# An inverse transform split by the parity of the bin: half of its products on TensorE, its two halves put together on VectorE

## The chip, the cores and the metric

The kernel runs on the 8 cores of one Trainium2 chip. The 32 sequences of the input are split over the cores, four to each, and the cores exchange nothing. The metric is the device time of the slowest core in microseconds (us), the median of several runs. TensorE is PE in the views (PEld is its loading of weights), VectorE is DVE, ScalarE is ACT, GpSimd is POOL, and SyncE, which issues the transfers, is SP.

## The reference, cut to what matters

A decoder layer of three parts, each behind a layer norm and added to x. The change is in the first part, an attention by circular convolution; after it come a cross attention of 16 heads against a context, and a feed-forward part.

```python
def _L0_attn_ref(x, Wq, bq, Wk, bk, Wv, bv):
    ...
    query = unit_projection(jnp.einsum('bsd,ed->bse', x, Wq) + bq)
    keys = unit_projection(jnp.einsum('bsd,ed->bse', x, Wk) + bk)
    values = unit_projection(jnp.einsum('bsd,ed->bse', x, Wv) + bv)
    x_k = bind(keys, values)
    s = jnp.cumsum(x_k, axis=1)
    out = unbind(s, query)
    return out
...
x = x + _L0_attn_ref(_layernorm(x, axis=-1), ...)
x = x + _L0_xattn_ref(_layernorm(x, axis=-1), ctx_1024, ...)
x = x + _L0_ffn_ref(_layernorm(x, axis=-1), ...)
```

Here `unit_projection(f)` is the inverse transform of fft(f)/(|fft(f)| + 1e-8), `bind(a, b)` that of fft(a)·fft(b), and `unbind(s, a)` that of fft(s)·conj(fft(a)). x is (32, 256, 256) in float32.

## The kernel before, in words

Each core takes its four sequences (batches 0 to 3 in the code) one behind the other, but lets their steps overlap. A sequence is 256 rows by 256 columns, held as two tiles of 128 rows.

In the first part everything between the two transforms is done in the bins. Three weight matrices are multiplied by the transform's matrix once (`fold`, and `fold_out` on ACT, L996, copies each product out of PSUM), so that one product gives a row's spectrum: 256 numbers, the real parts of bins 0 to 128 and then the imaginary parts of bins 1 to 127. Per batch the steps of the first part that matter here are:

- `cumsum` on PE (L640, L641) sums the bound spectra over the rows, once `bind` on POOL (L298, L299) has made them.
- `g_real`, `g_imag`, `g_real_sum`, `g_imag_sum` multiply the sums by the conjugate of the query's spectrum, into the tile `g_sb` (L355 to L372). The first three lie mostly on DVE and the last on POOL.
- `turn_g` on PE (L562) transposes g, and ACT copies it out (`gT`, L1055).
- `inverse` on PE (L587, called by `full_rows_times`) multiplies gT by the inverse transform's matrix `idft_sb`. For each of two row tiles it takes two chunks of 128 bins, and each of these four products streams 256 columns of `idft_sb` past 128 columns of weights from gT.
- `residual` on DVE (L1373) adds the result in PSUM to x, into the tile `x1`.
- `x1_stats` and `x1_moments` on DVE (L1342 to L1351), `inv_std` on POOL (L1772 to L1781), `h2_norm` on ACT (L1062; on DVE, L291, for batch 3), `turn_h2` on PE (L562) and `proj_q` on PE (L579) lead from x1 to the queries of the second part, which SP copies into `q_stack` (L458). `max_scores` on PE (L701) reads that stack, `maxima` on DVE (L1412) takes the largest score of each row.

Each engine runs a list of such calls that is written out by hand at the end of its block, the steps of the four batches mixed; each step waits on counting semaphores, and a table `BANK` says which PSUM bank each uses. Nothing is moved at run time: an instruction that waits holds up all that is behind it on its engine. On PE, `keep_warm` (L596) adds products whose result nobody reads.

Of the kernel before, what the change touches and what calls it, by code (L numbers as in the profile page):

```python
# [6 lines left out]
ALU = mybir.AluOpType  # L7
ACT = mybir.ActivationFunctionType
# [6 lines left out]
P = 128  # L15
# [3 lines left out]
D = 256  # L19
H = 16  # L20
DH = D // H
ST = S // P
DC = D // P
# [19 lines left out]
BANK = {  # L43
    "fold": (0, 4, 2),
    "turn_h": (5, 7, 6, 3),
    "spec_q": (5, 5, 7, 6),
    "cumsum": (2, 6, 3, 2),
    "turn_g": (1, 3, 7, 7),
    "inverse": (4, 5, 0, 6),
    "turn_h2": (1, 4, 2, 3),  # L50
    "proj_q": (6, 4, 3, 3),
# [28 lines left out]
def decoder_kernel(nc, x, ctx, attn_w, wq, wk, wv, wo, rows, columns, wr_t, wk_t, wv_t, dft, idft, squares, out):  # L80

    with ExitStack() as stack:
        def sb(name, shape, dt=F32):
            return stack.enter_context(nc.sbuf_tensor(name, list(shape), dt))

        def sem(name):
            return stack.enter_context(nc.semaphore(name))


        wf = sb("wf", [P, DC, 3, D])  # L90
        wq_sb = sb("wq_sb", [P, DC, D])
        wk_sb = sb("wk_sb", [P, DC, D])
        wv_sb = sb("wv_sb", [P, 2, DC, D], F32R)
        idft_sb = sb("idft_sb", [P, DC, D])
# [18 lines left out]
        x_sb = sb("x_sb", [P, B, ST, D])  # L113
# [14 lines left out]
        bound = sb("bound", [P, ST, D])  # L128
        unit_q = sb("unit_q", [P, ST, D])
        sums = sb("sums", [P, ST, D])  # L130
        g_odd = sb("g_odd", [P, ST, P])
        g_cross = sb("g_cross", [P, ST, D])
        g_sb = sb("g_sb", [P, ST, D])
        gT = sb("gT", [P, DC, S])
        x1 = sb("x1", [P, ST, D])
# [24 lines left out]
        def bank(i):  # L160
            return pairs[i // 2][:, 512 * (i % 2):512 * (i % 2 + 1)]

        def flat(a):
            return a.rearrange("p a n -> p (a n)")

        def cut(a, first, *shape):

            names = "abc"[:len(shape)]
            n = int(np.prod(shape))
            return a[:, first:first + n].rearrange(f"p ({' '.join(names)}) -> p {' '.join(names)}",  # L170
                                                   **dict(zip(names[1:], shape[1:])))
# [12 lines left out]
        wv_raw = cut(late, 0, DC, D)  # L184
# [22 lines left out]
        raw_in = [sem(f"raw_in{i}") for i in range(4)]  # L207
# [24 lines left out]
        cumsum_mm, sums_done = sem("cumsum_mm"), sem("sums_done")  # L232
        g_re_products, g_im_products, g_done = sem("g_re_products"), sem("g_im_products"), sem("g_done")
        g_turned, gT_done = sem("g_turned"), sem("gT_done")
        inverse_mm, x1_done, x1b_done = sem("inverse_mm"), sem("x1_done"), sem("x1b_done")
        h2_turned, h2T_done = sem("h2_turned"), sem("h2T_done")
        q_mm, qT_done, q_hi, q_lo, q_turned, o_set = (sem("q_mm"), sem("qT_done"), sem("q_hi"), sem("q_lo"),
                                                      sem("q_turned"), sem("o_set"))
# [21 lines left out]
        def ends(a):  # L260

            return a[:, :, 0:2 * P:P]

        def bins(a, half):

            return a[:, :, half * P + 1:(half + 1) * P]
# [5 lines left out]
        def need(eng, semaphore, count):  # L272

            if count > 0:
                eng.wait_ge(semaphore, count)
# [19 lines left out]
        def scale_spectrum(eng, to, a, factors_of, done):  # L295
            both = to[:].rearrange("p s (c n) -> p s c n", c=2)[:, :, :, 1:P]
            wide = factors_of[:, :, 1:P].unsqueeze(2).to_broadcast([P, ST, 2, P - 1])
            eng.tensor_tensor(both, a.rearrange("p s (c n) -> p s c n", c=2)[:, :, :, 1:P], wide, ALU.mult)  # L298
            eng.tensor_tensor(ends(to), ends(a), factors_of[:, :, 0:P + 1:P], ALU.mult).then_inc(done, 1)  # L299
# [44 lines left out]
        def unit(eng, b):  # L344
# [2 lines left out]
            eng.wait_ge(inv_done, b + 1)  # L347
            scale_spectrum(eng, unit_q, spec[:, :, 2], inv[:, :, 1], unit_q_done)

        def g_real(eng, b):  # L350

            need(eng, g_turned, b)
            eng.wait_ge(unit_q_done, b + 1)
            eng.wait_ge(sums_done, b + 1)
            eng.tensor_tensor(g_sb[:, :, 0:P + 1], sums[:, :, 0:P + 1], unit_q[:, :, 0:P + 1], ALU.mult)  # L355
            eng.tensor_tensor(g_odd[:, :, 1:P], bins(sums, 1), bins(unit_q, 1), ALU.mult).then_inc(g_re_products, 1)

        def g_real_sum(eng, b):
            eng.wait_ge(g_re_products, b + 1)
            eng.tensor_tensor(bins(g_sb, 0), bins(g_sb, 0), g_odd[:, :, 1:P], ALU.add).then_inc(g_done, 1)  # L360

        def g_imag(eng, b):

# [5 lines left out]

        def g_imag_sum(eng, b):  # L370
            eng.wait_ge(g_im_products, b + 1)
            eng.tensor_tensor(bins(g_sb, 1), bins(g_cross, 1), bins(g_cross, 0), ALU.subtract).then_inc(g_done, 1)  # L372

        def q_low(eng, b):
            eng.wait_ge(qT_done, b + 1)
# [50 lines left out]
        def _(sp):  # L426
            def load(dst, src, done):
                sp.dma_start(dst, src.rearrange("(c p) n -> p c n", p=P)).then_inc(done, 16)
# [10 lines left out]
                sp.dma_start(ident, squares[:, 2]).then_inc(consts_in, 16)  # L439

            def load_raw(i):
                load((wk_sb[:], wv_raw, idft_sb[:], wq_sb[:])[i], (wk, wv, idft, wq)[i], raw_in[i])

            def load_rows():
                sp.dma_start(vec[:], rows[0:2].partition_broadcast(P)).then_inc(rows_in, 16)
# [58 lines left out]
            load_aw(2)  # L504
            load_x(1)
            load_raw(0)
            load_rows()
            load_raw(1)
            load_x(3)
            load_raw(2)  # L510
            load_c(0)
            load_x(2)
# [36 lines left out]
        def _(pe):  # L549
            held = {}  # L550

            def take(banks, emptied, count):

                for wait in sorted({(held[i][0].name, held[i][1]): held[i] for i in banks if i in held}.items()):
                    pe.wait_ge(*wait[1])
                for i in banks:
                    held[i] = (emptied, count)
# [25 lines left out]
            def full_rows_times(to, left, right, done):  # L583

                for s in range(ST):
                    for c in range(DC):
                        last = pe.matmul(to[:, s * D:(s + 1) * D], left[:, c, s * P:(s + 1) * P], right[:, c],  # L587
                                         start=(s == 0 and c == 0), stop=(c == DC - 1), skip_group_check=True)
                last.then_inc(done, 1)
# [59 lines left out]
            def inverse(b):  # L649

                take((BANK["inverse"][b],), x1_done, b + 1)
                need(pe, raw_in[2], 16 if b == 0 else 0)
                pe.wait_ge(gT_done, b + 1)
                full_rows_times(bank(BANK["inverse"][b]), gT, idft_sb, inverse_mm)

            def turn_h2(b):
                take((BANK["turn_h2"][b],), h2T_done, b + 1)
# [165 lines left out]
            turn_g(0)  # L823
            spec_q(2)
            inverse(0)
            cumsum(1)
            keep_warm(3, 2)
# [5 lines left out]
            turn_g(1)  # L833
            proj_q(0)
            inverse(1)
            cumsum(2)
            keep_warm(3, 2)
# [9 lines left out]
            proj_q(1)  # L847
            max_scores(0, 3)
            inverse(2)
            keep_warm(3, 1)  # L850
            max_scores(0, 4)
# [135 lines left out]
        def _(act):  # L987
# [5 lines left out]

            def fold_out(i):
                act.wait_ge(wf_mm, i + 1)
                act.activation(wf[:, :, i], bank(BANK["fold"][i]).rearrange("p (c n) -> p c n", c=DC), ACT.Copy) \  # L996
                    .then_inc(wf_done, 1)

            def weight_high():
# [176 lines left out]

            exp_tables()
            fold_out(0)
            fold_out(1)
            h_turned_out(0)  # L1180
            weight_high()
            fold_out(2)
            spec_kv_out(0, 0)
            spec_kv_out(0, 1)
# [132 lines left out]
        def _(v):  # L1317
# [52 lines left out]
            def residual(b):  # L1370
                need(v, x1b_done, b)
                v.wait_ge(inverse_mm, b + 1)
                v.tensor_tensor(flat(x1[:]), x_sb[:, b].rearrange("p s n -> p (s n)"), bank(BANK["inverse"][b]), ALU.add) \  # L1373
                    .then_inc(x1_done, 1)

            def x1_stats(b):
                v.wait_ge(x1_done, b + 1)
# [210 lines left out]
            kv_imag(v, 1)  # L1588
            squares_added(1)
            g_real(v, 0)  # L1590
            g_imag(v, 0)
            g_real_sum(v, 0)
            k_low(1)
            kv_real(v, 1)
            log_kv(v, 1)
            kv_real_sum(v, 1)
            h_norm(v, 3)
            unit(v, 1)
            residual(0)
            x1_stats(0)  # L1600
            x1_moments(0)
            squares_added(2)
            g_real(v, 1)
            g_imag(v, 1)
            v_out(1)
            g_real_sum(v, 1)
            kv_real(v, 2)
            x1_plus_b1(v, 0)
# [4 lines left out]
            x1_moments(1)  # L1613
            q_low(v, 0)
            g_real(v, 2)
            g_real_sum(v, 2)
            k_low(2)
            kv_imag(v, 3)
# [134 lines left out]
        def _(pool):  # L1753
# [63 lines left out]
            bind(pool, 0)  # L1817
            inv_std(3, 0)
            g_imag_sum(pool, 0)
            kv_imag_sum(pool, 1)  # L1820
            bind(pool, 1)
            kv_imag(pool, 2)
            inv_std(0, 1)
            g_imag_sum(pool, 1)
            log_kv(pool, 2)
            kv_imag_sum(pool, 2)
            bind(pool, 2)
            stack_ones(2)
            inv_std(1, 1)
            g_imag(pool, 2)  # L1830
            g_imag_sum(pool, 2)
            q_low(pool, 1)
            inv_std(2, 1)
# [87 lines left out]
```

## Time and profile before

| | us |
|---|---|
| median of 3 runs | 177.59 |
| lowest of the runs | 177.14 |
| the profiled execution | 178.14 |
| its slowest core, first to last instruction | 175.4 |
| the other cores of that execution | 173.3 to 175.2 |
| PE, DVE, ACT, POOL busy | 155.6, 134.4, 112.2, 77.5 |

The views below are all of the slowest core, core 2. The profiled execution is 0.55 us above the median, and 2.7 us of its time lie outside the span that the views show. The granted clock of PE was 0.995 of its full speed over the span and 1.00 from 10.8 to 153 us.

### The profile page before, as it was taken

The page shows a single profiled execution, that of the slowest core. Times are in us where ns is not written, and L with a number is a line of the kernel's source. Part 1 is how long each engine was busy: PE and PEld are TensorE (multiplying, and loading weights), DVE is VectorE, ACT ScalarE, POOL GpSimd, SP SyncE. Part 2 cuts the span into 40 slices and gives each one's busy share as a digit, 9 for nine tenths or more (in the row PEclk, how much of TensorE's full clock was granted, in tenths as well). Part 3 has the DMA queues.
Part 4 walks back from the last instruction along what each step waited for, and adds up shares of the span by engine and source line. Part 5 has one row for each costly group of instructions (what it writes and reads, how often), then busy time and mean ns, then how long its engine had stood idle before and what let it go on. Part 6 is the DMA issues. An engine that isn't in the chain of part 4 may idle for free.

```text
span 175.2 us, 3273 instructions; the slowest of 8 cores (173.3 to 175.4 us)
## 1 busy us (share of the span) xinstructions
PE 155.6 (89%) x1074; PEld 112.0 (64%) x1074; DVE 134.4 (77%) x312; ACT 112.2 (64%) x173; POOL 77.5 (44%) x140
## 2 busy tenths in 40 slices
PE   0269999999999969999899999999899998899990
PEld 0148586667777557876567667665555677687870
DVE  1392528887867659999889499899799998989743
ACT  2002658969795685477658986987999967361320
POOL 4206350633858711679722313744427257675000
PEclk9999999999999999999999999999999999999998
DMA  4887109909901998840930899050000000010102
GB/s 101 223 212 218 72 0 144 217 6 147 212 0 30 139 133 122 132 47 15 141 38 11 127 121 120 4 179 17 0 15 0 0 6 0 0 60 2 60 26 94
DMA packets 13880, 13.97 MB, mean 80 GB/s; under 512 B 1384, under 2 KB 13096, under 8 KB 13864
## 3 DMA queue, kind: packets, MB, share of 16 engines
q1 hardware_dynamic: 13864, 13.78, 43.6%
q8 instruction: 8, 0.13, 0.3%
q14 instruction: 8, 0.07, 0.2%
HBM read 6.24 MB, written 1.05 MB: 42 GB/s over the span
## 4 chain that ended last, share of the span: by engine, by line
PE 63%; DVE 12%; ACT 8%; DMA 7%; issue 5%; POOL 2%; SPq 1%; DVEq 0%; ACTq 0%; POOLq 0%
PE banks L587 17%; PE banks L625 8%; PE banks L579 6%; PE banks L701 5%; PE banks L607 5%; PE banks L741 5%; DMA k_stack<-k_parts 4%; PE banks L562 4%; ACT probs L1112 4%; PE banks L788 3%; DMA spec<-in_attn_w 3%; PE banks L724 3%; PE banks L640 2%; DVE small_sb L1434 2%; PE banks L596 2%
## 5 line engine op out<-in xcount | busy, mean ns | idle before, releaser
L1412 DVE TENSOR_REDUCE neg_max<-banks 128x4 f32<-128x1024 f32 x32 | 37.8, 1217 | 5.6 <-PE banks L701 5.4
L1112 ACT ACTIVATE probs<-banks 128x1024 f32<-128x1024 f32 x32 | 31.3, 1029 | 5.5 <-PE banks L724 5.0
L741 PE MATMUL banks<-probs,v_sb 128*32 128x256 f32 x256 | 16.7, 384 | 0.0
L701 PE MATMUL banks<-k_stack,q_stack 48*128 48x256 f32 x128 | 13.3, 308 | 2.2 <-issue 1.6
L625 PE MATMUL banks<-wf,hT 128*128 128x512 f32 x32 | 14.5, 595 | 0.0
L701 PEld LDWEIGHTS banks<-k_stack,q_stack 48*128 48x128 f32 x128 | 9.2, 185 | 6.8 <-issue 4.6
L724 PE MATMUL banks<-q_stack,k_stack 51*128 51x256 f32 x128 | 13.3, 311 | 0.1
L724 PEld LDWEIGHTS banks<-q_stack,k_stack 51*128 51x128 f32 x128 | 9.1, 185 | 5.5 <-issue 2.5
L996 ACT ACTIVATE wf<-banks 128x512 f32<-128x512 f32 x3 | 1.8, 597 | 14.6 <-PE banks L607 14.6
L741 PEld LDWEIGHTS banks<-probs,v_sb 128*32 128x32 f32 x256 | 6.9, 109 | 6.0 <-issue 1.0
L1800 POOL TENSOR_TENSOR small_sb<-small_sb,eps_sb 128x2 f32<-128x2 f32 x12 | 3.7, 304 | 15.6 <-DVE small_sb L1442 15.6
L607 PE MATMUL banks<-sq,spec 128*128 128x256 f32 x24 | 8.5, 532 | 2.2 <-DVE spec L1331 2.2
L298 POOL TENSOR_TENSOR bound<-kv,inv 128x508 f32<-128x508 f32 x4 | 5.7, 1432 | 10.1 <-ACT inv L1045 9.3
L377 POOL TENSOR_TENSOR q_parts<-qT,q_parts 128x512 fp32r<-128x512 f32 x3 | 3.8, 1280 | 14.0 <-ACT q_parts L1072 13.9
L625 PEld LDWEIGHTS banks<-wf,hT 128*128 128x128 f32 x32 | 5.9, 190 | 6.0 <-issue 5.7
L1805 POOL TENSOR_TENSOR small_sb<-small_sb,half_neg 128x2 f32<-128x2 f32 x12 | 9.0, 747 | 1.5
L562 PE MATMUL banks<-ident_sb,h_sb 128*128 128x128 f32 x16 | 2.9, 310 | 7.2 <-DVE h_sb L291 7.2
L607 PEld LDWEIGHTS banks<-sq,spec 128*128 128x128 f32 x24 | 6.6, 279 | 4.1 <-issue 2.5
L1772 POOL TENSOR_TENSOR var_eps<-moments,eps_sb 128x2 f32<-128x2 f32 x8 | 2.5, 307 | 14.7 <-DVE moments L1351 14.7
L788 PE MATMUL banks<-h,spec 128*128 128x256 f32 x32 | 7.7, 384 | 0.7 <-DVE h L1541 0.7
L579 PE MATMUL banks<-h2T,wq_sb 128*128 128x256 f32 x32 | 7.9, 390 | 0.3 <-ACT h2T L1068 0.3
L587 PE MATMUL banks<-wo_sb,sq 128*128 128x256 f32 x32 | 7.7, 383 | 0.4 <-DVE sq L1485 0.4
(172 smaller groups left out, 403.5 us busy)
## 6 DMA issues: line engine op xcount, KB each, us to landing
k_stack<-k_parts SPq DMA_DIRECT2D x24, 128.0 KB, 4.9
q_stack<-q_parts SPq DMA_DIRECT2D x24, 128.0 KB, 4.9
x_sb<-in_x SPq DMA_DIRECT2D x4, 256.0 KB, 8.3
cT<-in_ctx SPq DMA_DIRECT2D x4, 256.0 KB, 6.4
out_rows<-x_sb SPq DMA_DIRECT2D x4, 256.0 KB, 2.1
spec<-in_attn_w SPq DMA_DIRECT2D x3, 256.0 KB, 5.8
ffn_rows<-in_rows SPq DMA_DIRECT2D x1, 512.0 KB, 5.9
sq<-in_dft SPq DMA_DIRECT2D x1, 256.0 KB, 4.5
```

The costliest lines, as they stand in the source:

```text
L562: last = pe.transpose(to[:, c * S + s * P:c * S + (s + 1) * P], source[:, s, c * P:(c + 1) * P], ident)
L579: last = pe.matmul(to[:, m * S:(m + 1) * S], weight[:, c, m * P:(m + 1) * P], right[:, c], start=(m == 0 and c == 0), stop=(c == DC - 1), ...
L587: last = pe.matmul(to[:, s * D:(s + 1) * D], left[:, c, s * P:(s + 1) * P], right[:, c], start=(s == 0 and c == 0), stop=(c == DC - 1), sk ...
L607: last = pe.matmul(to[:, c * D:(c + 1) * D], aw[:, i, e, c * P:(c + 1) * P], dft_sb[:, e], start=(c == 0 and e == 0), stop=(e == DC - 1), ...
L625: last = pe.matmul(to, hT[:, c, s * P:(s + 1) * P], wf[:, c, 0:2].rearrange("p i n -> p (i n)"), start=(c == 0), stop=(c == DC - 1), skip_ ...
L701: last = pe.matmul(to[:, 512 * c + s * S:512 * c + (s + 1) * S], q_stack[here, b % R, j, s * P:(s + 1) * P], k_stack[here, b % R, j], star ...
L724: last = pe.matmul(to[:, 512 * c + s * S:512 * c + (s + 1) * S], k_stack[here, b % R, j, s * P:(s + 1) * P], q_stack[here, b % R, j], star ...
L741: last = pe.matmul(to[2 * DH * j:2 * DH * (j + 1), (g % 2) * S:(g % 2 + 1) * S], v_sb[:, b % R, s, h], probs[:, h % 8, s], start=(s == 0), ...
L788: last = pe.matmul(to[:, m * S:(m + 1) * S], wkf_sb[:, c, m * P:(m + 1) * P], xk[:, c], start=(m == 0 and c == 0), stop=(c == DC - 1), ski ...
L1112: act.activation(probs[:, 2 * (j % 4):2 * (j % 4) + 2].rearrange("p h s n -> p (h s n)"), pairs[T_PAIR[b][j]][:], ACT.Exp, scale=SOFTMAX_S ...
L1412: v.tensor_reduce(neg_max[:, b % R, :, 2 * j:2 * j + 2].rearrange("p s c -> p c s"), pairs[N_PAIR[b][j]][:].rearrange("p (c s n) -> p c s ...
L1805: pool.tensor_tensor(f_rstd[:, n], f_var[:, n], half_neg[:], ALU.pow).then_inc(f_rstd_done[n], 1)
```

## The change

Even bins of a spectrum give a signal whose second half repeats the first, and odd bins one whose second half is the first with its sign turned. The changed kernel sorts the bins by parity. The rows of `idft_sb` are loaded two to a partition, so that its chunk 0 holds the even rows and chunk 1 the odd ones; `fold_out` writes the spectra's columns with the even bins ahead of the odd ones in each half; the four g steps work in that order and leave the 128 even numbers of g in the first half of `g_sb` and the odd ones in the second. `inverse` then makes four products of 128 columns each, the even and the odd part of the first half of a row, and `residual` puts them together in three instructions: x plus the even part into both halves of x1, then, behind a wait on a semaphore of its own engine, the odd part added to the first half and subtracted from the second.

The lists of calls and the table `BANK` are the same.

```diff
+        def add_bins(eng, half, parts, op):
+
+            first, second = (parts[:, :, P:D], parts[:, :, 0:P])
+            for odd, start in ((0, 1), (1, 0)):
+                here = slice(odd * (P // 2) + start, (odd + 1) * (P // 2))
+                at = odd * P + half * (P // 2)
+                last = eng.tensor_tensor(g_sb[:, :, at + start:at + P // 2], first[:, :, here], second[:, :, here], op)
+            last.then_inc(g_done, 1)
...
-            eng.tensor_tensor(g_sb[:, :, 0:P + 1], sums[:, :, 0:P + 1], unit_q[:, :, 0:P + 1], ALU.mult)
-            eng.tensor_tensor(g_odd[:, :, 1:P], bins(sums, 1), bins(unit_q, 1), ALU.mult).then_inc(g_re_products, 1)
+            eng.tensor_tensor(g_odd[:], sums[:], unit_q[:], ALU.mult)
+            eng.tensor_tensor(ends_by_parity(g_sb), ends(sums), ends(unit_q), ALU.mult).then_inc(g_re_products, 1)
...
-            eng.tensor_tensor(bins(g_sb, 0), bins(g_sb, 0), g_odd[:, :, 1:P], ALU.add).then_inc(g_done, 1)
+            add_bins(eng, 0, g_odd, ALU.add)
...
-            eng.tensor_tensor(bins(g_sb, 1), bins(g_cross, 1), bins(g_cross, 0), ALU.subtract).then_inc(g_done, 1)
+            add_bins(eng, 1, g_cross, ALU.subtract)
...
+                if i == 2:
+                    sp.dma_start(idft_sb[:], idft.rearrange("(p c) n -> p c n", c=DC)).then_inc(raw_in[i], 16)
...
-                full_rows_times(bank(BANK["inverse"][b]), gT, idft_sb, inverse_mm)
+                to = bank(BANK["inverse"][b])
+                for s in range(ST):
+                    for c in range(DC):
+                        last = pe.matmul(to[:, s * D + c * P:s * D + (c + 1) * P], gT[:, c, s * P:(s + 1) * P], idft_sb[:, c, 0:P],
+                                         start=(s == 0 and c == 0), stop=True, skip_group_check=True)
+                last.then_inc(inverse_mm, 1)
...
-                act.activation(wf[:, :, i], bank(BANK["fold"][i]).rearrange("p (c n) -> p c n", c=DC), ACT.Copy) \
+                act.activation(by_parity(wf[:, :, i]), fold_by_parity(bank(BANK["fold"][i])), ACT.Copy) \
...
-                v.tensor_tensor(flat(x1[:]), x_sb[:, b].rearrange("p s n -> p (s n)"), bank(BANK["inverse"][b]), ALU.add) \
-                    .then_inc(x1_done, 1)
+                halves = bank(BANK["inverse"][b]).rearrange("p (s c n) -> p s c n", s=ST, c=DC)
+                v.tensor_tensor(x1[:].rearrange("p s (c n) -> p s c n", c=DC), x_sb[:, b].rearrange("p s (c n) -> p s c n", c=DC),
+                                halves[:, :, 0].unsqueeze(2).to_broadcast([P, ST, DC, P]), ALU.add).then_inc(x1_even, 1)
+                v.wait_ge(x1_even, b + 1)
+                v.tensor_tensor(x1[:, :, 0:P], x1[:, :, 0:P], halves[:, :, 1], ALU.add)
+                v.tensor_tensor(x1[:, :, P:D], x1[:, :, P:D], halves[:, :, 1], ALU.subtract).then_inc(x1_done, 1)
```

The instructions of DVE around the residual of batch 0, with the semaphores that they wait for. Buffer numbers are left out, so x is the tile x1, and 128x4x127 is a shape. Before:

```order
L298 TENSOR_TENSOR unit_q<-spec,inv 128x4x127 [waits inv_done,spec_done,g_done]
L299 TENSOR_TENSOR unit_q<-spec,inv 128x4
L1373 TENSOR_TENSOR x<-x_sb,banks 128x512 [waits inverse_mm]
L1342 BN_STATS stats<-x 128x6 [waits x1_done]
L1342 BN_STATS stats<-x 128x6
L1349 MEMSET guard 128x1 [waits stats_done1]
L1351 BN_AGGR moments<-stats 128x2 x2
L1367 SCALAR_TENSOR_TENSOR mag<-sq 128x6x127 [waits log2_done,sq_done]
```

And the same place on DVE after the change:

```order
L306 TENSOR_TENSOR unit_q<-spec,inv 128x4x127 [waits inv_done,spec_done,g_done]
L307 TENSOR_TENSOR unit_q<-spec,inv 128x4
L1403 TENSOR_TENSOR x<-x_sb,banks 128x512 [waits inverse_mm]
L1406 TENSOR_TENSOR x<-x,banks 128x2x128 [waits x1_even]
L1407 TENSOR_TENSOR x<-x,banks 128x2x128
L1371 BN_STATS stats<-x 128x6 [waits x1_done]
L1371 BN_STATS stats<-x 128x6
L1378 MEMSET guard 128x1 [waits stats_done1]
L1380 BN_AGGR moments<-stats 128x2 x2
L1396 SCALAR_TENSOR_TENSOR mag<-sq 128x6x127 [waits log2_done,sq_done]
```

One instruction of 512 elements has become three, of 512, 256 and 256, ahead of the statistics and of batch 2's squares (`mag`); the same three stand at the other residuals.

PE around the inverse transform of batch 0, which sits between a product of batch 2 and the running sum of batch 1. Before:

```order
L625 MATMUL banks<-wf,hT 128x512 x4
L562 MATMUL banks<-ident_sb,g_sb 128x128 x4
L587 MATMUL banks<-wf,hT 128x256 x4
L587 MATMUL banks<-idft_sb,gT 128x256 x4
L640 MATMUL banks<-bound,tri 128x512
```

And after, on the same engine:

```order
L649 MATMUL banks<-wf,hT 128x512 x4
L586 MATMUL banks<-ident_sb,g_sb 128x128 x4
L611 MATMUL banks<-wf,hT 128x256 x4
L681 MATMUL banks<-idft_sb,gT 128x128 x4
L664 MATMUL banks<-bound,tri 128x512
```

Nothing changes places; four products have 128 columns in place of 256.

## Rows read from the trace of the kernel before

**Rows 1.** The page's part 4: shares of the chain that ended last, by engine.

```profile
PE 63%; DVE 12%; ACT 8%; DMA 7%; issue 5%; POOL 2%; SPq 1%; DVEq 0%; ACTq 0%; POOLq 0%
```

**Rows 2.** That chain in order of time: start, duration (us), what.

```profile
26.38 1.47 PE banks L570 x12
...
41.14 3.46 PE banks L587 x16
44.60 0.97 PE banks L640 x2
...
47.45 0.85 ACT mag L1030
...
51.71 1.97 PE banks L579 x8
53.67 1.73 PE banks L587 x8
...
87.62 1.92 PE banks L587 x8
```

**Rows 3.** DVE in time: start, us, line, form, count, [idle before it and releaser].

```profile
28.90 0.74 DVE L1402 TENSOR_TENSOR v_sb<-banks,vec 128x256 f32<-128x256 f32 x2
...
44.63 0.69 DVE L1373 TENSOR_TENSOR x<-x_sb,banks 128x512 f32<-128x512 f32 x1 [0.45 <-PE banks L587]
...
47.15 0.17 DVE L1368 TENSOR_SCALAR mag<-sq 128x12 f32<-128x12 f32 x1
...
55.51 0.69 DVE L1373 TENSOR_TENSOR x<-x_sb,banks 128x512 f32<-128x512 f32 x1 [1.03 <-PE banks L587]
...
70.31 0.69 DVE L1373 TENSOR_TENSOR x<-x_sb,banks 128x512 f32<-128x512 f32 x1 [0.20 <-PE banks L587]
71.03 0.75 DVE L1342 BATCH_NORM_STATS2 stats<-x 128x6 f32<-128x256 f32 x2
...
89.70 0.68 DVE L1373 TENSOR_TENSOR x<-x_sb,banks 128x512 f32<-128x512 f32 x1
...
92.96 0.74 DVE L291 TENSOR_SCALAR h<-x,moments,rstd 128x256 f32<-128x256 f32 x2
```

**Rows 4.** Groups by line and form: busy us, mean ns | idle before.

```profile
L587 PEld LDWEIGHTS banks<-idft_sb,gT 128*128 128x128 f32 x32 | 5.9, 190 | 1.0
...
L1088 ACT ACTIVATE o_sb<-banks 128x512 f32<-128x512 f32 x4 | 4.4, 1089 | 0.7 <-PE banks L674 0.7
...
L372 POOL TENSOR_TENSOR g_sb<-g_cross 128x254 f32<-128x254 f32 x4 | 3.0, 753 | 3.0 <-DVE g_cross L368 2.9
...
L360 DVE TENSOR_TENSOR g_sb<-g_sb,g_odd 128x254 f32<-128x254 f32 x4 | 1.8, 440 | 0.0
```

**Rows 5.** ACT and PE in time, where the folded weights are copied out.

```profile
17.37 0.60 ACT L996 ACTIVATE wf<-banks 128x512 f32<-128x512 f32 x1 [2.16 <-PE banks L607]
17.86 0.68 ACT L1008 ACTIVATE hT<-banks,one 128x512 f32<-128x512 f32 x1
...
18.89 3.60 PE L625 MATMUL banks<-wf,hT 128*128 128x512 f32 x8
```

**Rows 6.** POOL in time: the end of a bind, and a reciprocal root.

```profile
44.12 0.21 POOL L299 TENSOR_TENSOR bound<-kv,inv 128x4 f32<-128x4 f32 x1
...
92.03 0.70 POOL L1775 TENSOR_TENSOR rstd<-var_eps,half_neg 128x2 f32<-128x2 f32 x1
```

**Rows 7.** SP in time: the transfers of batch 0's queries are issued.

```profile
55.30 4.48 SPq L458 DMA_DIRECT2D q_stack<-q_parts  x6
```

**Rows 8.** PE in time, at its waits.

```profile
64.95 0.98 PE L701 MATMUL banks<-k_stack,q_stack 48*128 48x256 f32 x12 [1.46 <-issue]
...
75.16 0.63 PE L562 MATMUL banks<-ident_sb,h 128*128 128x128 f32 x4 [0.19 <-ACT h L1062]
...
85.65 0.63 PE L562 MATMUL banks<-ident_sb,g_sb 128*128 128x128 f32 x4 [0.56 <-DVE g_sb L360]
...
111.03 0.73 PE L701 MATMUL banks<-k_stack,q_stack 48*128 48x256 f32 x8 [0.30 <-DMA k_stack<-k_parts]
```

More of the change, by code:

```diff
@@ L130, in decoder_kernel @@
         sums = sb("sums", [P, ST, D])
-        g_odd = sb("g_odd", [P, ST, P])
+        g_odd = sb("g_odd", [P, ST, D])
         g_cross = sb("g_cross", [P, ST, D])
@@ L234, in decoder_kernel @@
         g_turned, gT_done = sem("g_turned"), sem("gT_done")
-        inverse_mm, x1_done, x1b_done = sem("inverse_mm"), sem("x1_done"), sem("x1b_done")
+        inverse_mm, x1_even, x1_done, x1b_done = sem("inverse_mm"), sem("x1_even"), sem("x1_done"), sem("x1b_done")
         h2_turned, h2T_done = sem("h2_turned"), sem("h2T_done")
@@ L262, in ends, with by_parity, fold_by_parity @@
             return a[:, :, 0:2 * P:P]
+        def by_parity(a):
+            return a.rearrange("p c (half odd n) -> p c half odd n", half=2, odd=2)
+        def fold_by_parity(a):
+            return a.rearrange("p (c half n odd) -> p c half odd n", c=DC, half=2, odd=2)
         def bins(a, half):
@@ L348, in unit, with ends_by_parity @@
             scale_spectrum(eng, unit_q, spec[:, :, 2], inv[:, :, 1], unit_q_done)
+        def ends_by_parity(a):
+            return a[:, :, 0:P:P // 2]
+        def add_bins(eng, half, parts, op):
[5 more added lines that the diff above has]
+            last.then_inc(g_done, 1)
         def g_real(eng, b):
@@ L441, in load_raw @@
             def load_raw(i):
-                load((wk_sb[:], wv_raw, idft_sb[:], wq_sb[:])[i], (wk, wv, idft, wq)[i], raw_in[i])
+                if i == 2:
+                    sp.dma_start(idft_sb[:], idft.rearrange("(p c) n -> p c n", c=DC)).then_inc(raw_in[i], 16)
+                else:
+                    load((wk_sb[:], wv_raw, None, wq_sb[:])[i], (wk, wv, None, wq)[i], raw_in[i])
             def load_rows():
```

## The prediction, made before the changed kernel ran

> **What bounds the kernel now.** I read the chain of waits first. It runs 63% on PE and 12% on DVE [rows 1], and the inverse transforms lie on it: the one of batch 0 is the second half of the stretch at 41.14, that of batch 1 stands at 53.67 with 1.73 us for its 8 records (each product shows as two), that of batch 3 at 87.62 with 1.92 [rows 2]; batch 2's reads the same. That alone says that whatever PE saves there comes off the time. A chain, though, names only what came last, so next I looked, in the time-ordered views of PE, DVE, ACT and POOL, at what comes just behind it at each inverse. The reader is to see there that DVE had next to no time to spare: it waited for the inverse 0.45, 1.03, 0.20 and 0 us ahead of its four residuals [rows 3]. From there a string of small steps on DVE, POOL and ACT leads to a wait of PE, as at 75.16, where PE waits 0.19 us for h2 [rows 8]. So the change makes a PE step shorter and the step right behind it longer, on a path where both count.
>
> **What PE saves.** Four products of 256 columns take 1.73 us. With 128 columns the streaming alone would take half, 0.87. But each record also loads 128 columns of weights. The nearest row for loads that set the pace is the value projection of L570, 12 records in 1.47 us, 0.1225 each [rows 2]; 8 of these are 0.98. The other end is the load's own duration, 190 ns [rows 4], were none of it hidden: 8 x 0.19 = 1.52. I take 0.98, since L570's loads have the same shape and run back to back as these would. PE saves 0.75 an inverse, bounds 0.21 and 0.87; 3.0 us in all.
>
> **What DVE pays.** The residual was one instruction of 0.69 us. It becomes one of the same size (0.69), a wait on DVE's own semaphore, and two instructions of 256 elements. Such a wait already stands behind the residual: it ends at 70.31 + 0.69 = 71.00 and its statistics start at 71.03, so 0.03. Two DVE instructions of 256 elements that read PSUM and one SBUF operand take 0.74 together, by L1402 at 28.90 [rows 3]. Sum 0.69 + 0.03 + 0.74 = 1.46, so +0.77 a batch. No row shows a read that repeats a stretch of PSUM; nothing makes it shorter than 0.69, and I take no extra.
>
> **Small edits.** Of the g steps, the product of 258 and 254 elements becomes one of 512 and one of 4: the same elements and the same count of instructions, taken as 0. Each sum of 254 elements becomes two of about 127. On DVE one took 0.44 [rows 4]; two take between the same and twice that, nearer the same, since elements don't grow: +0.1. On POOL 0.75 was one, and its smallest instruction here takes 0.21 [rows 6], so two are +0.2. For batches 0 to 2 the transposes of g wait behind other PE work. For batch 3 PE waits 0.56 us for DVE's sum at 85.65 [rows 8], so +0.1 counts there; without that cover it would be 4 x 0.1. The load of `idft_sb` moves the same bytes and is needed only in the stretch at 41.14 [rows 2]; it costs nothing, and if it came late, only the first inverse would wait.
>
> `fold_out` reads PSUM in steps of two elements. It has three instructions of 0.60; the second ends ahead of hT, which is done at 17.86 + 0.68 = 18.54 while PE takes it up only at 18.89 [rows 5], a slack of 0.35. The only row of an ACT copy of this size with a permuted pattern is L1088, 1.09 us [rows 4]: 0.49 more, of which 0.14 would get through. That row permutes its writes, not its reads, so I take 0 and keep 0.14 for the range. The Trainium skill (SBUF — State Buffer, section Door 1: The DMA port swizzle) says that PSUM is organised in lines of 8 bytes and that non-contiguous patterns there significantly slow matmuls; if ACT's reads suffered likewise, the estimate would be the L1088 end, and the sum 0.14 higher. No row of this trace shows a copy with such a read.
>
> **The path, batch by batch.**
>
> Batch 0. The inverse ends at 44.60 and would end at 43.85. On PE the next thing is the running sum of batch 1, which needs `bound`, done on POOL at 44.12 + 0.21 = 44.33 [rows 6]: PE can win at most 0.27 there. On DVE the residual starts 0.45 earlier at most (DVE was busy till then) and lasts 0.77 longer: it ends 0.32 later. Behind it on DVE are the statistics and the squares of batch 2 (L1368, done at 47.32), for which ACT's magnitudes at 47.45 wait. From there the chain runs on ACT to the h2T on which `proj_q` of batch 0 starts at 51.71 [rows 2]. Delay **+0.3**, PE's gain gone. The queries of batch 0 go out from 55.30 through six transfers [rows 7], and PE waits 1.46 us ahead of the first scores at 64.95 [rows 8]; I take that wait to be for those transfers, so the 0.3 stays.
>
> Batch 1. DVE had 1.03 us to spare: the residual starts 0.75 earlier, lasts 0.77 longer. **0**.
>
> Batch 2. DVE had 0.20 to spare, so the residual ends 0.77 - 0.20 = 0.57 later. Statistics, POOL's root, `h2_norm` and the transpose on PE at 75.16 follow one another; PE was already waiting there. **+0.6**, with PE's 0.75 spent in a longer wait.
>
> Batch 3. DVE had nothing to spare: +0.77. The root on POOL was done at 92.73 and `h2_norm` started on DVE at 92.96 [rows 3, 6], so 0.23 is slack: +0.54 at the transpose and at `proj_q`. Its queries and the keys queued behind them land last before the scores at 111.03, where PE waits 0.30 us for them [rows 8]. **+0.5**, and 0.1 from the sum of g.
>
> After 111 us nothing is changed; what follows moves as a whole. Sum 0.3 + 0 + 0.6 + 0.5 + 0.1 = **+1.5 us**. On the profiled execution, 178.14, that gives 179.6; that execution lies 0.55 above the median, so on the median of 177.59 I forecast **179.1**.
>
> **The rivals.**
>
> 1. PE is the bound and the others follow: its savings reach the end, 4 x 0.75 = 3.0, time 174.6 (174.1 with 0.87). For it: PE's share of the chain. Against it: the sums above find PE waiting behind three of four inverses. It decides if the strings behind the residuals have slack that the views hide. Chance 0.08.
>
> 2. Balance: the earlier end of the inverse pays for the longer residual in every batch, as in batch 1; time 177.6, and down to 176.6 if PE also keeps 0.27 of batch 0 and 0.75 of batch 1. For it: in batches 0 and 2 part of the residual's price is paid so already, and a shift may be used up in small waits between 76 and 111 us. Against it: PE's wait at 75.16 and DVE's zero at 89.70. Chance 0.27.
>
> 3. DVE bounds from the first residual on, and every added instruction counts with nothing won back: 4 x 0.77 + 4 x 0.1 + 0.14 = 3.6, time 181.2. For it: DVE's small waits. Against it: the 1.03 us ahead of batch 1's residual. Chance 0.10.
>
> 4. The products don't get shorter as they should, because loading weights bounds them: 0.21 saved in place of 0.75. Then the residual of batch 0 wins 0.21 in place of 0.45 and that of batch 1 0.21 in place of 0.75, +0.24 and +0.54; in batch 2 0.20 is won all the same. Time 179.1 + 0.8 = 179.9. Chance 0.05.
>
> **How the numbers follow.** The forecast has the remaining 0.50; its own range is 178.2 (one of the three delays used up, and some) to 180.2 (the other edits uncovered, 4 x 0.1 + 0.14, and PE's 0.21). The range that should hold 8 times in 10 takes in rivals 2 and 4 and the four residuals of rival 3 with the fold (3.1 + 0.14 = 3.2): 176.6 to 180.8. It leaves out rival 1 and the top of rival 3. A difference of 2%, 3.6 us, is about what a measurement of this kernel can tell from no change. Faster by that needs more than 3.0, the far end of rival 1: 0.03. Slower by that is most of rival 3: 0.08. Within 2%: 0.89.
>
> **What the profile of the changed kernel would show.** The inverses' 8 records in about 1.0 us; if 1.5, rival 4 holds. Three DVE instructions from start to end in 1.46 us at each residual, with DVE's wait ahead of them gone for batches 0, 2 and 3 and about 0.3 left for batch 1. PE's wait for h2 of batch 2 at about 1 us in place of 0.19. The first scores of batch 3 at about 112.4 in place of 111.0; if they stand at 111 or earlier, the delays were used up on the way and rival 2 holds. I'd be wrong above all if the wait at 64.95 is not for batch 0's queries, or if a string that I take as tight has slack.

## The result, and the profile after

The changed kernel takes 180.92 and 180.98 us, the kernel before 177.14, 177.59 and 178.49: a ratio of 1.0176, 95% interval 1.0132 to 1.0221, or some 3.1 us more. (Three more runs, 192.69 and 193.06 of the changed kernel and 193.84 of the kernel before, were disturbed by a lower clock on one die and are left out.) The forecast was 179.1, a ratio of 1.0085. So the sign was right and the size was half of what came.

The profiled execution took 180.92; its slowest core is core 4, while that of before was core 2. The cores of one execution do not start together: the queries' product of batch 0 starts at 50.24 to 51.71 on the eight cores of the kernel before. On the two cores shown the inverse of batch 0 starts at 42.71 before and 42.69 after, so their starts may be compared; for other pairs only the stretch from one instruction to another may.

The chain's shares, to be read against [rows 1]: PE has lost ten points, DVE has won eight.

```profile
PE 53%; DVE 20%; DMA 7%; ACT 7%; issue 7%; POOL 4%; SPq 1%; DVEq 0%; ACTq 0%; POOLq 0%
```

PE in time, with its waits in brackets, at the places of [rows 2, 8]; the first view is batch 1's inverse in the kernel before, the second the changed kernel:

```profile
53.51 1.89 PE L587 MATMUL banks<-idft_sb,gT 128*128 128x256 f32 x8
```

```profile
42.69 1.05 PE L681 MATMUL banks<-idft_sb,gT 128*128 128x128 f32 x8
44.45 1.10 PE L664 MATMUL banks<-bound,tri 128*128 128x512 f32 x2 [0.70 <-POOL bound L307]
...
51.95 1.97 PE L603 MATMUL banks<-h2T,wq_sb 128*128 128x256 f32 x8 [0.34 <-ACT h2T L1097]
53.75 1.05 PE L681 MATMUL banks<-idft_sb,gT 128*128 128x128 f32 x8
54.98 1.10 PE L664 MATMUL banks<-bound,tri 128*128 128x512 f32 x2 [0.18 <-POOL bound L307]
...
65.33 0.97 PE L730 MATMUL banks<-k_stack,q_stack 48*128 48x256 f32 x12 [2.02 <-issue]
...
68.59 1.16 PE L681 MATMUL banks<-idft_sb,gT 128*128 128x128 f32 x8
...
70.55 0.74 PE L730 MATMUL banks<-k_stack,q_stack 48*128 48x256 f32 x8 [0.47 <-DVE neg_max L1445]
...
72.01 0.50 PE L730 MATMUL banks<-k_stack,q_stack 48*128 48x256 f32 x4 [0.73 <-DVE x L1407]
...
76.04 0.63 PE L586 MATMUL banks<-ident_sb,h 128*128 128x128 f32 x4 [0.20 <-ACT h L1091]
...
87.83 0.63 PE L586 MATMUL banks<-ident_sb,g_sb 128*128 128x128 f32 x4 [1.84 <-DVE g_sb L368]
...
89.97 2.07 PE L681 MATMUL banks<-idft_sb,gT 128*128 128x128 f32 x8
...
114.71 0.74 PE L730 MATMUL banks<-k_stack,q_stack 48*128 48x256 f32 x8 [0.21 <-DMA k_stack<-k_parts]
```

The reader is to see three things. The inverse is shorter, as it should be: 1.05 for batch 1, where the same view of before has 1.89. Much of that time comes back as waits (0.70 behind batch 0's inverse, 0.18 behind batch 1's). And the delay of some 0.9 that stands at 76.04 (75.16 before) is 3.7 at the scores of batch 3 (111.03 before): most of what was not forecast comes between 76 and 95, and the row at 87.83 shows where it begins. PE waited 1.84 there, not 0.56, and then batch 3's inverse took 2.07 for 8 records that take 1.05 to 1.16 elsewhere.

DVE in time, the residuals of [rows 3], the maxima of batch 0's scores ahead of the third, and the sum of g of batch 3:

```profile
44.08 0.67 DVE L1403 TENSOR_TENSOR x<-x_sb,banks 128x512 f32<-128x512 f32 x1
44.79 0.42 DVE L1406 TENSOR_TENSOR x<-x,banks 128x256 f32<-128x256 f32 x1
45.13 0.41 DVE L1407 TENSOR_TENSOR x<-x,banks 128x256 f32<-128x256 f32 x1
...
54.91 0.69 DVE L1403 TENSOR_TENSOR x<-x_sb,banks 128x512 f32<-128x512 f32 x1 [0.21 <-PE banks L681]
...
65.87 4.62 DVE L1445 TENSOR_REDUCE neg_max<-banks 128x4 f32<-128x1024 f32 x4 [1.51 <-PE banks L730]
70.41 0.67 DVE L1403 TENSOR_TENSOR x<-x_sb,banks 128x512 f32<-128x512 f32 x1
...
85.97 1.71 DVE L368 TENSOR_TENSOR g_sb<-g_odd 128x126 f32<-128x126 f32 x2
...
92.14 0.69 DVE L1403 TENSOR_TENSOR x<-x_sb,banks 128x512 f32<-128x512 f32 x1
```

POOL at the same place:

```profile
85.40 0.87 POOL L368 TENSOR_TENSOR g_sb<-g_cross 128x126 f32<-128x126 f32 x2
86.22 1.30 POOL L404 TENSOR_TENSOR x_sb<-x,vec 128x512 f32<-128x512 f32 x1
```

The residual runs from 44.08 to 45.54, 1.46. The two halves of the sum at 85.97 take 1.71, where one instruction took 0.44 [rows 4]. The excess lies in the second half, as the view of the sum's line shows (least, median and greatest duration in ns):

```profile
L368 DVE TENSOR_TENSOR g_sb<-g_odd x8: 282/328/1350, 37.3 to 86.3; 128x126 f32<-128x126 f32 x4, 128x128 f32<-128x128 f32 x4
```

The one of 1350 starts at 86.3, just after POOL began to add b1 to x1 of batch 2 (`x_sb`, 86.22 for 1.30), and ends just behind it, at 87.68 against 87.52. Before, the one sum stood just ahead of that addition, and POOL was the one held, 1.45 for an instruction of 1.28 to 1.30. Both lines of before, DVE's and POOL's:

```profile
85.09 0.41 DVE L360 TENSOR_TENSOR g_sb<-g_sb,g_odd 128x254 f32<-128x254 f32 x1
...
85.18 1.45 POOL L383 TENSOR_TENSOR x_sb<-x,vec 128x512 f32<-128x512 f32 x1
```

The Trainium skill (SBUF — State Buffer, section Who interferes with whom) says that a DVE instruction with two inputs in SBUF contends with a GpSimd instruction that reads SBUF, that the port pair they share is an exclusive lock, and that the order of issue decides which of the two blocks. The trace agrees both ways round: 1.35 in place of 0.28 for DVE when POOL is first, 1.45 in place of 1.28 for POOL when DVE is, while DVE's 0.41 is no longer than elsewhere.

What came behind PE's wait, by stretches (length, busy us of PE, PEld, DVE, ACT and POOL, granted clock, DMA share, GB/s):

```profile
85.00:88.00 3.00, 1.16 (x13) 0.77 (x12) 3.00 (x4) 1.94 (x2) 2.53 (x5) 1.00 1.03 143
88.00:89.00 1.00, 1.00 (x10) 0.83 (x10) 0.82 (x1) 0.45 (x1) 0.00 (x0) 0.67 1.13 118
...
90.00:92.00 2.00, 2.00 (x12) 1.77 (x10) 2.00 (x2) 0.25 (x1) 0.00 (x0) 0.50 0.02 3
92.00:95.00 3.00, 3.00 (x27) 1.51 (x26) 2.45 (x9) 1.03 (x1) 1.06 (x5) 0.50 0.00 0
```

The granted clock fell to 0.50, 1.2 in place of 2.4 GHz, and stayed there from 88.3 to 95; the kernel before was at 1.00 from 80 to 100. On all 8 cores PE waited 1.72 to 1.84 for that sum, DVE's second half took 1.345 to 1.350, and the clock then was at 0.50 for 3.4 us (cores 1 and 5) to 6.8 us.

**The theory** after this look: the forecast's own terms hold, and the other half of the loss is one event, the collision of the split sum with POOL's addition, in two parts: PE's longer wait and the lower clock that follows it. **The rivals**: the longer residual alone costs all of it (as in rival 3 of the prediction), the clock falling by chance; or PE's saving is worth more than the small steps showed, and the sum of g hides it.

### The profile page after: what moved, and what is told of

It reads as the page before. It is cut to its first block, busy times and chain, and to the rows that moved or that the text cites. A ratio compares the mean times of both kernels' runs of the same rounds, so it can differ in the third digit from the quotient of the medians.

```text
span 178.8 us, 3289 instructions; the slowest of 8 cores (176.9 to 178.8 us)
## 1 busy us (share of the span) xinstructions
PE 155.4 (87%) x1074; PEld 111.9 (63%) x1074; DVE 139.4 (78%) x324; ACT 112.6 (63%) x173; POOL 78.5 (44%) x144
## 3 DMA queue, kind: packets, MB, share of 16 engines
HBM read 6.24 MB, written 1.05 MB: 41 GB/s over the span
## 4 chain that ended last, share of the span: by engine, by line
PE 53%; DVE 20%; DMA 7%; ACT 7%; issue 7%; POOL 4%; SPq 1%; DVEq 0%; ACTq 0%; POOLq 0%
PE banks L611 12%; PE banks L649 8%; PE banks L770 5%; PE banks L631 5%; DVE neg_max L1445 4%; PE banks L603 4%; PE banks L730 4%; DMA k_stack<-k_parts 4%; PE banks L586 4%; DMA spec<-in_attn_w 3%; PE banks L817 3%; PE banks L753 3%; ACT probs L1141 2%; PE banks L664 2%; DVE small_sb L1467 2%
## 5 line engine op out<-in xcount | busy, mean ns | idle before, releaser
L770 PE MATMUL banks<-probs,v_sb 128*32 128x256 f32 x256 | 17.5, 400 | 0.0
L730 PEld LDWEIGHTS banks<-k_stack,q_stack 48*128 48x128 f32 x128 | 9.7, 195 | 8.5 <-issue 6.1
L753 PE MATMUL banks<-q_stack,k_stack 51*128 51x256 f32 x128 | 13.9, 323 | 0.1
L753 PEld LDWEIGHTS banks<-q_stack,k_stack 51*128 51x128 f32 x128 | 9.6, 197 | 5.3 <-issue 2.4
```

The costliest lines, as they stand in the source:

```text
L730: last = pe.matmul(to[:, 512 * c + s * S:512 * c + (s + 1) * S], q_stack[here, b % R, j, s * P:(s + 1) * P], k_stack[here, b % R, j], star ...
L753: last = pe.matmul(to[:, 512 * c + s * S:512 * c + (s + 1) * S], k_stack[here, b % R, j, s * P:(s + 1) * P], q_stack[here, b % R, j], star ...
L770: last = pe.matmul(to[2 * DH * j:2 * DH * (j + 1), (g % 2) * S:(g % 2 + 1) * S], v_sb[:, b % R, s, h], probs[:, h % 8, s], start=(s == 0), ...
```

## The experiments

Each kernel was timed in five rounds against the kernel before; ratios are to that, with 95% intervals. 1% is about 1.8 us.

**POOL's addition waits for the sum.** The changed kernel with one wait ahead of the addition of b1, so that POOL can't get in between the halves:

```diff
+            pool.wait_ge(g_done, 8)
             x1_plus_b1(pool, 2)
```

> The changed kernel, but GpSimd's addition of b1 to x1 of batch 2 waits until both sums of g of batch 3 are done; VectorE's second half of that sum then has no GpSimd instruction with two SBUF operands beside it. Collision theory (that half was held up 1.3 us by GpSimd's addition, PE waited 1.84 us in place of 0.56, and PE's granted clock then fell to half): the second half takes 0.3 us, PE waits about 0.6 us for it, the clock stays at 1.00 from 80 to 100 us, the first scores of batch 3 come at about 112.5, and the time is 1.5 us above the kernel before (ratio 1.006 to 1.011). Rival (VectorE's longer residuals alone make the loss, and the clock would fall in any case): ratio 1.016 to 1.020 as in the changed kernel, the clock still at 0.5 for some us.

Measured: 1.0074 [1.0045, 1.0103], 1.3 us. DVE, POOL and PE in time, and a stretch behind it by the columns of above:

```profile
85.90 0.64 DVE L368 TENSOR_TENSOR g_sb<-g_odd 128x126 f32<-128x126 f32 x2
...
86.62 1.28 POOL L404 TENSOR_TENSOR x_sb<-x,vec 128x512 f32<-128x512 f32 x1 [0.42 <-DVE g_sb L368]
86.69 0.63 PE L586 MATMUL banks<-ident_sb,g_sb 128*128 128x128 f32 x4 [0.77 <-DVE g_sb L368]
...
88.39 1.16 PE L681 MATMUL banks<-idft_sb,gT 128*128 128x128 f32 x8
```

```profile
92.00:95.00 3.00, 2.87 (x38) 1.69 (x34) 2.62 (x9) 2.47 (x3) 1.36 (x4) 1.00 0.00 0
```

DVE's two halves take 0.64, PE waits 0.77, the clock stays at 1.00 there, on all 8 cores, and the inverse takes 1.16. One wait on POOL, no work less, takes 1.0% off the time. The first rival falls: with every residual as long as in the changed kernel, what is left is the size of the forecast.

**PE kept busy during the wait.** The changed kernel with 14 products of a constant tile, whose result nobody reads, ahead of batch 3's transposes of g; the kernel has such fillers elsewhere:

```diff
+            keep_warm(14, 6)
             turn_g(3)
```

> The changed kernel, with 14 products whose result nobody reads put on PE ahead of the transposes of g of batch 3, so that PE is busy while VectorE's sum is held up. The hold-up itself stays. Collision theory with the clock as its second part: the sum still takes 1.3 us longer and the transposes stand at about 87.8, but the clock stays at 1.00 behind them, the inverse of batch 3 takes 0.9 us in place of 2.0, and the time falls by about 1.0 us from the changed kernel (ratio to the kernel before 1.010 to 1.014). If the idle time there does not make the clock fall, it falls all the same and the ratio stays at 1.016 to 1.020.

Measured: 1.0104 [1.0068, 1.0141]. Engines in time, then a stretch:

```profile
86.41 1.71 DVE L368 TENSOR_TENSOR g_sb<-g_odd 128x126 f32<-128x126 f32 x2
86.55 1.70 PE L620 MATMUL banks<-still 128*128 128x256 bf16 x14
...
89.74 1.16 PE L681 MATMUL banks<-idft_sb,gT 128*128 128x128 f32 x8
```

```profile
88.00:90.00 2.00, 1.99 (x21) 1.46 (x19) 1.65 (x3) 1.21 (x3) 0.00 (x0) 1.00 1.13 124
```

The collision is all there (1.71), but the clock stays at 1.00 there, on all 8 cores, and the inverse takes 1.16, not 2.07. So it was PE's idleness that the fall of the clock followed, not the products behind it. By the ratios the clock is worth 0.7% (1.0176 to 1.0104, 1.3 us) and the bare wait 0.3% (to 1.0074, 0.5 us). Neighbouring intervals overlap, so that the two together cost about 1.0% is shown, how they share it only roughly.

The traces show the two parts core by core. From the transposes of h2 of batch 2 to batch 3's first scores PE needs 35.5 to 35.9 us in the kernel before, 36.2 to 36.3 in the first experiment, 37.0 to 37.1 here, and in the changed kernel 37.4 and 37.7 on the two cores where the clock fell for 3.4 us and 38.7 to 39.0 on the other six. In this stretch the bare wait is worth some 0.8, and the clock 0.3 to 0.7 on those two cores and 1.6 to 2.0 on the six.

**The split sum by itself.** The kernel before, whole inverses and one-instruction residuals, with nothing changed but this sum, made in two instructions:

```diff
-            eng.tensor_tensor(bins(g_sb, 0), bins(g_sb, 0), g_odd[:, :, 1:P], ALU.add).then_inc(g_done, 1)
+            for first, end in ((1, P // 2), (P // 2, P)):
+                last = eng.tensor_tensor(g_sb[:, :, first:end], g_sb[:, :, first:end], g_odd[:, :, first:end], ALU.add)
+            last.then_inc(g_done, 1)
```

> The kernel before with one edit: the sum of the real part of g in two instructions of 63 and 64 bins in place of one of 127. Nothing else of the change is in it. Collision theory: for batch 3 the second instruction stands beside GpSimd's addition and takes about 1.3 us; PE's wait ahead of the transposes of g grows from 0.56 to 1.6 us or more, and the time by 1.0 us, or by 2.0 if the clock falls too (ratio 1.005 to 1.012). If the split alone is harmless: 1.000, the two instructions together at about 0.5 us.

Measured: 1.0114 [1.0077, 1.0152], 2.0 us. Engines in time, the stretch behind, and the durations of the sum's line:

```profile
85.52 1.55 DVE L361 TENSOR_TENSOR g_sb<-g_sb,g_odd 128x126 f32<-128x126 f32 x2
85.61 1.31 POOL L385 TENSOR_TENSOR x_sb<-x,vec 128x512 f32<-128x512 f32 x1
...
87.22 0.63 PE L564 MATMUL banks<-ident_sb,g_sb 128*128 128x128 f32 x4 [1.69 <-DVE g_sb L361]
88.69 3.57 PE L589 MATMUL banks<-idft_sb,gT 128*128 128x256 f32 x8
```

```profile
89.00:90.00 1.00, 1.00 (x4) 0.74 (x3) 1.00 (x2) 0.45 (x1) 0.00 (x0) 0.50 0.38 36
```

```profile
L361 DVE TENSOR_TENSOR g_sb<-g_sb,g_odd x8: 279/288/1346, 35.9 to 85.7; 128x126 f32<-128x126 f32 x4, 128x128 f32<-128x128 f32 x4
```

The second half again takes 1346 ns, PE waits 1.55 to 1.69, and the clock falls there on all 8 cores, without any of the parity in the transform. The edit that the prediction gave 0.1 us is enough to cost 2.0.

**The parity without the split.** The other way round: the changed inverse and residual, but the bins stay in their natural order, so `fold_out` and the g steps are those of before; the transposes take every second column of g instead:

```diff
-                turn(bank(BANK["turn_g"][b]), g_sb, g_turned)
+                to = bank(BANK["turn_g"][b])
+                for s in range(ST):
+                    for c in range(DC):
+                        last = pe.transpose(to[:, c * S + s * P:c * S + (s + 1) * P], g_sb[:, s, c:D:DC], ident)
+                last.then_inc(g_turned, 1)
```

> The inverse by parity and the residual in three instructions, as in the changed kernel, but the spectra and g keep their old order: the transposes of g read every second column, and the sum stays one instruction. So the half products and the longer residual are alone. Collision theory: the clock stays at 1.00, PE's wait ahead of the transposes of batch 3 is about 0.6 us, and the time is 1.4 us above the kernel before (ratio 1.005 to 1.011), as forecast for these two parts. Rival (the residuals alone make the loss): 1.015 to 1.020. A strided read of weights may cost the transposes up to their own 0.44 us each.

Measured: 1.0055 [1.0027, 1.0084], 1.0 us. Engines in time, and the weight loads of the strided transposes:

```profile
86.68 0.41 DVE L381 TENSOR_TENSOR g_sb<-g_sb,g_odd 128x254 f32<-128x254 f32 x1
86.77 1.46 POOL L404 TENSOR_TENSOR x_sb<-x,vec 128x512 f32<-128x512 f32 x1
87.24 0.72 PE L674 MATMUL banks<-ident_sb,g_sb 128*128 128x128 f32 x4 [0.55 <-DVE g_sb L381]
```

```profile
L674 PEld LDWEIGHTS banks<-ident_sb,g_sb x16: 194/207/217, 39.6 to 87.6; 128*128 128x128 f32 x16
```

One sum of 0.41, a wait of 0.55, and POOL is held instead (1.46). Weights with a step of two columns load in 207 ns against 140 in the changed kernel, and four such transposes take 0.72 against 0.63: cheap beside the split. Of the versions here that make all four inverses by parity and the whole of x1 it has the lowest ratio (its interval overlaps the first experiment's), yet it is not faster than the kernel before.

**What PE's saving is worth with the residual unchanged.** The kernel of the first experiment, cut to the residual's first instruction. It leaves out the odd bins' part of x1, so it computes something else; its use is its time.

```diff
-                v.wait_ge(x1_even, b + 1)
-                v.tensor_tensor(x1[:, :, 0:P], x1[:, :, 0:P], halves[:, :, 1], ALU.add)
-                v.tensor_tensor(x1[:, :, P:D], x1[:, :, P:D], halves[:, :, 1], ALU.subtract).then_inc(x1_done, 1)
```

> As the run in which GpSimd waits, and the residual keeps only its first instruction: the odd bins' part is left out of x1, so the output is not the reference's. PE makes its half products, VectorE pays nothing more for them than before. This tells what PE's shorter products are worth. Theory (behind each inverse another engine is late, so PE's saving reaches the end almost nowhere): the loss of 0.7% of that run goes, and little more: ratio to the kernel before 0.996 to 1.002. Rival 1 of the prediction (PE is the bound once VectorE is relieved): 4 x 0.84 = 3.4 us faster, ratio 0.981.

Measured: 0.9976 [0.9954, 0.9999], 0.4 us less than before (0 to 0.8). PE in time:

```profile
44.08 1.10 PE L664 MATMUL banks<-bound,tri 128*128 128x512 f32 x2 [0.71 <-POOL bound L307]
...
73.90 0.63 PE L586 MATMUL banks<-ident_sb,h 128*128 128x128 f32 x4 [0.19 <-ACT h L1091]
```

Four inverses of 0.84 less, residuals of the old length, and the time moves by 0.4: most of the saving turns into waits (0.71 behind the first inverse). The sum of g is still split here, and PE waits 0.69 to 0.79 for it in place of 0.56, which may hide up to 0.2 more. That ends the second rival here, and the prediction's first (174.6, 0.983 of before). From this kernel to the first experiment's, 0.9976 to 1.0074, the added 0.77 a residual costs 1.0%: 1.7 us of the 3.1 that four times 0.77 make.

**The batches apart.** Three versions of the one with strided transposes, where only the named batches are made by parity and the others whole, with a residual of one instruction.

```diff
+BY_PARITY = (0, 1)
...
+                if b not in BY_PARITY:
+                    full_rows_times(bank(BANK["inverse"][b]), gT, idft_sb, inverse_mm)
+                    return
```

Batches 0 and 1:

> As the run with strided transposes, but only batches 0 and 1 take the half products and the residual in three instructions; batches 2 and 3 take the full product and the residual in one, as before. By the prediction's terms 0.3 + 0: ratio 1.000 to 1.003. If every residual's added time counted alike: half of the loss of the run with all four, 1.003, so this run alone decides little; with the next one it does.

Measured: 1.0040 [1.0013, 1.0066], 0.7 us, a little above what was expected, with the forecast's 0.3 within the interval.

Batches 2 and 3:

> The complement: half products and three-instruction residuals only in batches 2 and 3. By the prediction's terms 0.6 + 0.5: 1.1 us, ratio 1.004 to 1.008, PE's wait at the transposes of h2 of batch 2 longer than 0.19 by what it saved, and the transposes of batch 3 about 1.1 us later than before. If PE's savings paid there, or if batches 0 and 1 made the loss: 1.000 to 1.003.

Measured: 1.0066 [1.0042, 1.0090], 1.2 us, where the forecast has 1.1. PE's wait for h2 of that batch, which was expected to grow, stays at 0.17 to 0.20 on all cores; PE waits for the residual of batch 2 at the place of the changed kernel:

```profile
72.27 0.50 PE L738 MATMUL banks<-k_stack,q_stack 48*128 48x256 f32 x4 [0.73 <-DVE x L1419]
```

Batch 1 alone:

> Only batch 1 takes the half products and the residual in three instructions; there VectorE had waited 1.03 us for the inverse. By the prediction's term for batch 1, 0: ratio 0.998 to 1.001, so at best no loss. This is also the version most likely to beat the kernel before, by the 0.2 us that PE wins ahead of the running sum of batch 2.

Measured: 0.9998 [0.9972, 1.0025]: no loss, and no gain either. DVE still has a wait of 0.17 ahead of that residual:

```profile
54.27 0.69 DVE L1415 TENSOR_TENSOR x<-x_sb,banks 128x512 f32<-128x512 f32 x1 [0.17 <-PE banks L689]
```

## Why the prediction was wrong

**The step that failed** is the one on the split sum of g of batch 3, "two take between the same and twice that, nearer the same, since elements don't grow: +0.1". That speaks of DVE's own work, and there it is not far off: the two halves take 0.64 for 0.41 where POOL keeps away. But with POOL beside it the two took 1.71, so "twice that" was no bound. The step looked at DVE alone, and not at what POOL had ready. Before, POOL's addition began 0.09 behind the one sum, and the sum still took 0.41; with two instructions the addition got in ahead of the second. PE's wait grew by 1.3, not 0.1, and the clock, to which the prediction gave no term, came down behind it. No rival had this. What an isolated run of that edit cost (1.1%), and what the wait on POOL took back (1.0%), settle it as the cause of the missing half.

**The other steps**, one by one.

- PE's saving: 0.84 an inverse against 0.75 forecast and a bound of 0.87. The loads hide almost wholly; rival 4 is out. The row of L570 behind the 0.75 was no pure row of loads: its records stream 256 columns each (128x256 in the trace), so that it came near is in part luck.
- The residual: 1.46 forecast, 1.46 measured.
- DVE's slack: the waits ahead of batches 0, 2 and 3 are gone, 0.21 is left in batch 1 (forecast 0.3).
- Batch 0: the queries' product starts at 51.95 and not 51.71, +0.24 for +0.3 (from the start of the inverse it comes 9.26 us later on all 8 cores, 9.00 before), and PE's gain is gone (0.70 of waiting). The first scores start 0.4 later, which fits a wait for the queries, as taken; from core to core the stretch between the two varies by more than the delay.
- Batch 2: the transposes come 0.88 later where 0.9 was forecast as the sum of batches 0 to 2. Batch 2's own part is 0.5 for 0.6: from the first scores to these transposes 10.7 us on the cores at full clock, 10.2 before. The way there was another than the one given: the wait for h2 stays at 0.20 (1 us was forecast). PE gives its saving back at 70.55, where it waits 0.47 for `neg_max` on DVE, work that stands ahead of the residual and ends at 70.49, and it loses the time at 72.01, where the next scores need a bank that the residual's last instruction must release first. The total was right, the wait named was not.
- `fold_out`, which reads PSUM in steps of two: this view of its line in the changed kernel has the durations in ns:

```profile
L1025 ACT ACTIVATE wf<-banks x3: 597/597/597, 14.5 to 19.1; 128x512 f32<-128x512 f32 x3
```

The same as before, 597. What the prediction kept at 0.14, should ACT's reads suffer by the rule that it cited from the Trainium skill (SBUF — State Buffer, section Door 1: The DMA port swizzle), is zero; no run here shows a matmul on such a pattern.

- The sum without the g term, 1.4, stands against 1.0 (0.5 to 1.5) measured with the whole sum of g, and 1.3 (0.8 to 1.8) with the halves kept together, where the forecast has 1.5.
- Batch 3's scores: 112.4 forecast, 114.71 measured. Without the collision, in the first experiment, the stretch to them from the transposes of batch 2 is some 0.5 longer than before, where the forecast has 0.6.

Rival 3, DVE bounding throughout, gave 181.2, near the time that came, but not for its reason: batch 1 by itself costs nothing.

**Open**: how exactly the 1.0% is divided between wait and clock; and whether batches 0 and 1 cost the forecast 0.3 or up to 1.2 of the whole time, of which the traces show 0.2 to 0.3 as far as the queries' product of batch 0.

## What to carry to other kernels

When an edit cuts one instruction in two on an engine that shares something with another, ask what that other engine has ready at that moment, and read both engines side by side in time; the cost of the cut is not only the second instruction's own, but can be the whole of what gets in between, here 1.3 us. Halving a product pays only as far as PE was the last to arrive: here four savings of 0.84 were worth 0.4 us even with nothing put in their place. And a PE wait that grows must be priced with the clock behind it, which here cost about twice the wait (0.7% against 0.3%, roughly).

## What the runs showed of the hardware

A wait of PE of 1.55 to 1.84 us ahead of batch 3's transposes of g was followed by 3.4 to 6.8 us at half the clock, on all 8 cores of the changed kernel and of the split sum alone; with PE filled, on none. But the length of the wait doesn't tell it alone. The changed kernel's wait of 2.02 ahead of the first scores left core 4 at full clock:

```profile
63.00:65.00 2.00, 0.31 (x3) 0.07 (x1) 1.36 (x3) 1.71 (x4) 0.00 (x0) 1.00 1.18 129
65.00:67.00 2.00, 1.67 (x16) 1.49 (x17) 1.13 (x1) 1.16 (x2) 0.00 (x0) 1.00 1.13 126
```

In the same execution, behind waits of 1.81 and 1.82, the clock of cores 1 and 5 fell; this is core 1, then core 5:

```profile
65.00:68.00 3.00, 3.00 (x9) 2.14 (x8) 3.00 (x3) 0.12 (x1) 0.00 (x0) 0.58 1.12 138
...
65.00:68.00 3.00, 3.00 (x8) 1.95 (x8) 3.00 (x3) 0.03 (x1) 0.00 (x0) 0.58 1.09 134
```

Such a fall between 62 and 72 us stands on one to three cores of seven of the other nine profiled executions, the slowest core of the first, second and fourth experiments told here among them, and on none in that of the kernel before. Counting cores whose mean clock is under 0.99, wherever it fell, over the runs that the ratios use: 46 of 376 for the kernel before in the rounds of the experiments, 29 of 96 and 23 of 96 for the first and the fourth experiment, but 16 of 16 for the changed kernel and 45 of 48 for the split sum alone. What the split did was to turn an occasional loss into one that nearly every core has in every run.
